# Attention outputs of twelve batches carried through device memory, and the first score pass in 128x32 tiles

## The diff under test

In batches 2 to 13 the copy of bank_o goes to device memory (spill), and comes back in two reads: the numerators as attT, already in the layout that the projection wants, and the denominators as 128x16. VectorE inverts those, a transfer writes them back, another reads each of them 16 times (spread), and VectorE multiplies numerators by them. The first two and last two batches keep the transposes. The rows of w_out, w_proj and b_v are loaded in the new order of heads. In all batches the 128x128 score matmuls of pass 1 become four of 128x32. All timetables are new.

```diff
 SYNC_PLAN = {
...
+    ("spill", 0): (None, None, 323, 408, 463, 571, 677, 771, 963, 1054, 1245, 1403, 1485, 1600, None, None),
+    ("fetch", 0): (None, None, 385, 467, 578, 687, 783, 911, 1064, 1187, 1351, 1504, 1605, 1724, None, None),
+    ("put_back", 0): (None, None, 405, 496, 622, 707, 834, 949, 1096, 1224, 1396, 1531, 1631, 1752, None, None),
+    ("spread", 0): (None, None, 425, 523, 654, 745, 861, 973, 1138, 1242, 1431, 1551, 1652, 1778, None, None),
...
 TENSOR_PLAN = {
...
-    ("scores", 0, 0): (59, 75, 144, 185, 258, 309, 454, 499, 670, 726, 934, 1103, 1246, 1370, 1566, 1667),
-    ("fine_mask", 0, 0): (61, 80, 153, 191, 263, 315, 456, 501, 673, 739, 938, 1110, 1249, 1375, 1568, 1672),
+    ("scores", 0, 0): (53, 74, 129, 157, 279, 318, 430, 484, 637, 768, 853, 952, 1137, 1221, 1439, 1606),
+    ("fine_mask", 0, 0): (55, 82, 131, 158, 281, 321, 442, 485, 645, 772, 856, 961, 1141, 1227, 1442, 1616),
...
-    ("tokens", 0): (173, 250, 306, 378, 464, 639, 715, 892, 974, 1199, 1398, 1459, 1614, 1725, 1805, 1968),
-    ("project", 0): (203, 284, 369, 402, 508, 663, 743, 951, 1053, 1241, 1488, 1550, 1640, 1774, 1860, 2000),
+    ("tokens", 0): (178, 245, None, None, None, None, None, None, None, None, None, None, None, None, 1802, 1911),
+    ("project", 0): (213, 267, 461, 555, 678, 777, 903, 1020, 1177, 1276, 1496, 1599, 1701, 1814, 1858, 1957),
...
 SCALAR_PLAN = {
...
-    ("sums_out", 0): (167, 234, 299, 370, 429, 627, 703, 884, 968, 1179, 1385, 1444, 1607, 1715, 1778, 1962),
+    ("sums_out", 0): (171, 238, 302, 361, 439, 529, 672, 740, 954, 1013, 1236, 1397, 1464, 1580, 1792, 1895),
...
 VECTOR_PLAN = {
...
+    ("normalise", 0): (185, 249, 455, 550, 673, 769, 887, 1006, 1170, 1269, 1459, 1585, 1682, 1812, 1815, 1917),
+    ("invert", 0): (None, None, 400, 490, 605, 706, 819, 946, 1092, 1220, 1387, 1528, 1629, 1748, None, None),
...
 def timetable(plan, n_batches):
 
     numbers = [(turn, step, n * n_batches // len(turns)) for step, turns in plan.items()
-               for n, turn in enumerate(turns)]
+               for n, turn in enumerate(turns) if turn is not None]
     return [(step, k) for _, step, k in sorted(numbers)]
+
+
+def before(batches, k):
+
+    return len([b for b in batches if b < k])
 
 
 def wait(engine, semaphore, count):
...
     NB = x.shape[0]
     NG = NB // 2
     assert NB % 4 == 0
-    CONSTANTS = (3, 3, 4, 3)
+    BY_PE = (0, 1, NB - 2, NB - 1)
+    BY_DMA = tuple(k for k in range(NB) if k not in BY_PE)
+    CONSTANTS = (3, 5, 5, 3)
+    H = P // 2
 
     with ExitStack() as ctx:
         def sb(name, shape, dt=F32):
...
         wu_in = uv[:]
         wv_in = hid[:].rearrange("p k f n -> p k (f n)")
 
+
+        spill_d = [nc.dram_tensor(f"spill_d{i}", (2, 2 * HPU, KT * P), F32) for i in (1, 2)]
+        spill_o = [nc.dram_tensor(f"spill_o{i}", (2, 2, P, KT * P), F32) for i in (1, 2)]
 
         bank_s = [ctx.enter_context(nc.psum_tensor(f"bank_s{i}", [P, 512], F32)) for i in range(2)]
         bank_t = [ctx.enter_context(nc.psum_tensor(f"bank_t{i}", [P, 512], F32)) for i in range(2)]
...
         pv_done = [sem(f"pv_done{i}") for i in (1, 2)]
         o_out = [sem(f"o_out{i}") for i in (1, 2)]
         tok_psum = [sem(f"tok_psum{i}") for i in (1, 2)]
+        spilled = [sem(f"spilled{i}") for i in (1, 2)]
+        den_in = [sem(f"den_in{i}") for i in (1, 2)]
+        den_back = [sem(f"den_back{i}") for i in (1, 2)]
+        gathered = [sem(f"gathered{i}") for i in (1, 2)]
         recip_done = [sem(f"recip_done{i}") for i in (1, 2)]
         normed = [sem(f"normed{i}") for i in (1, 2)]
         attT_psum = [sem(f"attT_psum{i}") for i in (1, 2)]
...
 
                 loads = (
                     [(ident_b[:], ident_bf), (mask_sb[:], masks), (ident_f[:], ident)],
-                    [(bv_col[:], b_v), (wout_sb[:], w_out.rearrange("(k p) n -> p k n", p=P)),
+                    [(bv_col[H * g:H * g + H, :, None], b_v.rearrange("(c r) g -> g r c", c=KT)[g, :, :, None])
+                     for g in range(2)] +
+                    [(wout_sb[H * g:H * g + H], w_out.rearrange("(g c r) n -> g r c n", g=2, c=KT)[g])
+                     for g in range(2)] + [
                      (bout_sb[:], b_out.partition_broadcast(P))],
-                    [(wproj_sb[:], w_proj.rearrange("(k p) n -> p k n", p=P)),
+                    [(wproj_sb[H * g:H * g + H], w_proj.rearrange("(g c r) n -> g r c n", g=2, c=KT)[g])
+                     for g in range(2)] + [
                      (bproj_sb[:], b_proj.partition_broadcast(P)),
                      (gatew_sb[:], gate_w.rearrange("(k p) n -> p k n", p=P)),
                      (iota_sb[:], iota8.partition_broadcast(P))],
...
                 )[n]
                 assert len(loads) == CONSTANTS[n]
                 for dst, src in loads:
-                    sp.dma_start(dst, src).then_inc(consts_in[n], 16)
+                    with nc.allow_non_contiguous_dma(reason="four bytes a row, once"):
+                        sp.dma_start(dst, src).then_inc(consts_in[n], 16)
 
             def stack_ctx(p, part_no):
 
...
                 sp.wait_ge(maxT_out[i], k + 1)
                 sp.dma_start(stacked_rows(name, slice(KS, KS + 2), k, slice(0, HEADS)), negmax_T[i][:])\
                     .then_inc(max_rows[i][k % 2], 16)
+
+            def spill(i, k):
+
+                n = before(BY_DMA, k)
+                sp.wait_ge(o_out[i], k + 1)
+                wait(sp, gathered[i], 32 * (n - 1))
+                sp.dma_start(spill_o[i].ap()[n % 2].rearrange("g p n -> p g n"),
+                             o_sb[:].rearrange("p (g u) n -> p g (u n)", g=2)).then_inc(spilled[i], 16)
+
+            def fetch(i, k):
+
+                n = before(BY_DMA, k)
+                sp.wait_ge(spilled[i], 16 * (n + 1))
+                wait(sp, proj_psum[i], k)
+                rows = spill_o[i].ap()[n % 2].rearrange("g (a v) n -> (g a) v n", v=VW)
+                sp.dma_start(rden[i][:], rows[:, HD].rearrange("r (q h) -> r q h", h=HEADS)).then_inc(den_in[i], 16)
+                sp.dma_start(attT[i][:].rearrange("p t n -> p (t n)"), rows[:, 0:HD]).then_inc(gathered[i], 16)
+
+            def put_back(i, k):
+
+                n = before(BY_DMA, k)
+                sp.wait_ge(recip_done[i], k + 1)
+                sp.dma_start(spill_d[i].ap()[n % 2].rearrange("r (q h) -> r q h", h=HEADS), rden[i][:])\
+                    .then_inc(den_back[i], 16)
+
+            def spread(i, k):
+
+                n = before(BY_DMA, k)
+                sp.wait_ge(den_back[i], 16 * (n + 1))
+                rows = spill_d[i].ap()[n % 2]
+                sp.dma_start(att[i][:].rearrange("p h d -> p (h d)"),
+                             rows[:, None, :].broadcast_to([2 * HPU, HD, KT * P])).then_inc(gathered[i], 16)
 
             for (step, *which), k in timetable(SYNC_PLAN, NB):
                 p, ring = k // 2, k // 2 % 2
...
                     stack_ctx(p, which[0])
                 elif step == "stack_x1":
                     stack_x1(k, which[0])
+                elif step == "spill":
+                    spill(which[0], k)
+                elif step == "fetch":
+                    fetch(which[0], k)
+                elif step == "put_back":
+                    put_back(which[0], k)
+                elif step == "spread":
+                    spread(which[0], k)
                 elif step == "stack_max1":
                     stack_maxima(0, "q", k)
                 elif step == "stack_max2":
...
                 bank = bank_s[u % 2]
                 for a in range(HPU):
                     h = HPU * u + a
-                    pe.matmul(bank[:, a * P:(a + 1) * P], stacked_rows(q, slice(0, KS), k, h),
-                              stacked_rows(kk, slice(0, KS), k, h), start=True, stop=False, skip_group_check=True)
+                    for r in range(P // MB):
+                        rows = slice(MB * r, MB * (r + 1))
+                        pe.matmul(bank[rows, a * P:(a + 1) * P], stacked_rows(q, slice(0, KS), k, h)[:, rows],
+                                  stacked_rows(kk, slice(0, KS), k, h), start=True, stop=False,
+                                  tile_position=(0, MB * r), skip_group_check=True)
                 reader[f"s{u % 2}"] = maxed[i], UNITS * k + u + 1
 
             def fine_mask(i, k, u):
...
                 if u == 0:
                     pe.wait_ge((v_out, val2_ready)[i], k + 1)
                     take("o")
-                    reader["o"] = normed[i], k + 1
+                    reader["o"] = (normed if k in BY_PE else o_out)[i], k + 1
                 pe.wait_ge(masked[i], UNITS * k + u + 1)
                 for a in range(HPU):
                     mm = pe.matmul(bank_o[VW * a:VW * a + VW, u * P:(u + 1) * P],
...
                     mm = pe.transpose(bank_x[:, t * P:(t + 1) * P],
                                       att[i][:].rearrange("p h d -> p (h d)")[:, t * P:(t + 1) * P], ident_f[:])
                 mm.then_inc(attT_psum[i], 1)
```

(154 more changed lines are left out.)

225 lines of the change are left out of this document (74 added, 151 removed), and 6 rows, old and new, of the table SYNC_PLAN.

## What the kernel has to compute

```
def attn(x):                              # 16 heads of 16
    qkv = x @ w_qkv + b_qkv
    q, k, v = heads(split(qkv))
    scores = q @ k.T * 16 ** -0.5
    scores = where(j >= i, scores, -inf)
    out = softmax(scores) @ v
    return out @ w_out + b_out

def xattn(x, ctx):
    scores = heads(x) @ heads(ctx).T * 16 ** -0.5
    scores = where(abs(j - i) > 64, -inf, scores)
    return softmax(scores) @ heads(ctx) @ W_proj.T + b_proj

def ffn(x):
    topv, topi = top_k(x @ gate_w, 2)
    w = softmax(topv)
    Y = (silu(x @ Wu) * (x @ Wv)) @ Wo    # 8 experts of 64
    return sum(take(Y, topi) * w)

x = layernorm(x + attn(x))
x = layernorm(x + xattn(x, ctx))
x = layernorm(x + ffn(x))
```

## Where the time went without the edit

| of the profiled execution | |
|---|---|
| its own time; its span on the slowest core | 352.16 us; 350.3 us |
| spans of the 8 cores | 345.3 to 350.3 us |
| TensorE matmul busy | 330.7 us, 94% |
| VectorE busy | 273.2 us, 78% |
| GpSimd busy | 236.7 us, 68% |
| ScalarE busy | 191.7 us, 55% |
| chain that ended last, share of TensorE | 72% |
| transfers of the two kinds of queue that issue from engines | 39.2 MB, 42.0% of 16 DMA engines' span |
| a 128 KB stack transfer of q, from issue to landing | 2.8 us, median |
| four transposes to tokens (L681), two of the output (L688), all batches | 20.3 and 12.9 us busy |
| pass 1 scores (L626), their masks (L637) | 49.0 and 27.9 us busy |

### One profiled run, no edit

How to read it: one execution, slowest core, us unless ns; L and a number is a source line. 1 busy time by engine, 2 the same in 40 slices (tenths; PEclk the granted TensorE clock), 3 DMA queues, 4 the chain that set the end, 5 groups by cost and what they waited for, 6 DMA issues and landing times.

```text
span 350.3 us, 10640 instructions; the slowest of 8 cores (345.3 to 350.3 us)
## 1 busy us (share of the span) xinstructions
PE 330.7 (94%) x3772; PEld 261.2 (75%) x3772; DVE 273.2 (78%) x621; ACT 191.7 (55%) x457; POOL 236.7 (68%) x456
## 2 busy tenths in 40 slices
PE   8889979899999999999998999999999999999993
PEld 3656667678687788788886888878788877778772
DVE  7977777668777889869887796988787877677764
ACT  2522756547648767364566566645665475445330
POOL 5444587499887598769677766867767886467421
PEclk9996999899999999999999999999999999999999
DMA  6997776576384435334555332252411321200001
GB/s 164 277 216 199 195 200 171 96 206 170 99 207 110 123 87 159 101 83 133 142 159 135 91 95 77 77 139 64 121 32 52 106 61 34 78 2 33 3 15 45
DMA packets 48541, 39.89 MB, mean 114 GB/s; under 512 B 6889, under 2 KB 45929, under 8 KB 48489
## 3 DMA queue, kind: packets, MB, share of 16 engines
q1 hardware_dynamic: 45033, 36.07, 38.5%
q10 hardware_dynamic: 3456, 3.15, 3.5%
HBM read 11.67 MB, written 2.10 MB: 39 GB/s over the span
## 4 chain that ended last, share of the span: by engine, by line
PE 72%; issue 6%; POOL 5%; DVE 5%; DMA 5%; SPq 3%; ACT 2%; POOLq 0%; DVEq 0%; ACTq 0%
PE bank_l L737 11%; PE bank_t L658 7%; PE bank_o L672 7%; PE bank_s L626 7%; PE bank_l L756 7%; PE bank_l L592 5%; PE bank_s L700 4%; PE bank_l L700 4%; PE bank_o L681 4%; PE bank_s L637 3%; PE bank_x L688 2%; PE bank_x L746 2%; PE bank_x L724 2%; DVE negmax L956 2%; DMA xtok_sb<-in_x 2%
## 5 line engine op out<-in xcount | busy, mean ns | idle before, releaser
L956 DVE TENSOR_REDUCE negmax<-bank_s 128x4 f32<-128x512 f32 x128 | 85.6, 682 | 21.1 <-PE bank_s L637 17.0
L874 ACT ACTIVATE probs<-bank_t 128x512 f32<-128x512 f32 x128 | 74.9, 600 | 31.2 <-PE bank_t L658 23.4
L1142 POOL TENSOR_SCALAR_AFFINE_SELECT probs<-probs 128x512 f32<-128x512 f32 x64 | 41.7, 663 | 11.9 <-ACT probs L874 11.8
L672 PE MATMUL bank_o<-probs,val 128*32 128x128 f32 x1024 | 41.8, 276 | 1.4 <-POOL probs L1142 0.8
L1147 POOL TENSOR_SCALAR_AFFINE_SELECT probs<-probs 128x256 f32<-128x256 f32 x64 | 27.7, 433 | 13.3 <-ACT probs L874 13.0
L592 PE MATMUL bank_l<-xT_hl,wqkv_hl 128*128 128x256 f32 x192 | 29.9, 298 | 3.0 <-POOL xT_hl L1186 1.6
L756 PE MATMUL bank_l<-wo_sb,hid 128*128 128x256 f32 x128 | 31.2, 387 | 0.7 <-ACT hid L922 0.7
L1166 POOL TENSOR_TENSOR rstd<-vareps,mhalf 128x1 f32<-128x1 f32 x48 | 28.2, 588 | 4.0
L592 PEld LDWEIGHTS bank_l<-xT_hl,wqkv_hl 128*128 128x128 f32 x192 | 25.2, 195 | 5.5 <-issue 2.5
L1163 POOL TENSOR_SCALAR vareps<-meanvar 128x1 f32<-128x1 f32 x48 | 12.1, 252 | 24.5 <-DVE meanvar L996 24.3
L672 PEld LDWEIGHTS bank_o<-probs,val 128*32 128x32 f32 x1024 | 24.2, 109 | 5.7 <-issue 2.2
(11 more groups left out here) (102 smaller groups left out, 773.5 us busy)
## 6 DMA issues: line engine op xcount, KB each, us to landing
stack_q<-part_q SPq DMA_DIRECT2D x48, 128.0 KB, 2.8
stack_ctx<-part_ctx SPq DMA_DIRECT2D x48, 128.0 KB, 2.9
stack_x<-part_x SPq DMA_DIRECT2D x96, 64.0 KB, 2.0
stack_k<-part_k SPq DMA_DIRECT2D x24, 128.0 KB, 2.7
stack_k<-part_k ACTq DMA_DIRECT2D x24, 128.0 KB, 3.1
xT_sb<-in_xT SPq DMA_DIRECT2D x8, 256.0 KB, 4.7
ctxT_sb<-in_ctxT SPq DMA_DIRECT2D x8, 256.0 KB, 4.1
ctxtok_sb<-in_ctx_tok SPq DMA_DIRECT2D x8, 256.0 KB, 4.1
```

The lines of the kernel that those rows point to most:

```text
L672: mm = pe.matmul(bank_o[VW * a:VW * a + VW, u * P:(u + 1) * P], val[:, k % 4, HPU * u + a, :], probs[:, u, a, :], start=True, stop=True, t ...
L874: act.activation(probs[:, u].rearrange("p a n -> p (a n)"), bank_t[u % 2][:], ACT.Exp, scale=SCALE).then_inc(exped[i], 1)
L956: dve.tensor_reduce(negmax[i][:, HPU * u:HPU * (u + 1)], bank_s[u % 2][:].rearrange("p (a n) -> p a n", a=HPU), AX_X, ALU.max, negate=True ...
L1142: pool.affine_select(out=pr, in_=pr, compare_op=ALU.is_ge, fill=0.0, base=0, pattern=[[0, HPU], [-1, P]], channel_multiplier=1).then_inc(m ...
```

## On the chip

The changed kernel takes 386.66 us (median of four runs, 382.98 to 389.8) against 351.76 us before in the same series.

What follows compares the result with a forecast made beforehand. TensorE was taken to bound the kernel where the change acts: 351.9 - 15.5 (transposes) + 4 (small matmuls) - 2 (fewer steps) + 3 (delayed stacks, reordered start) = 341 us, 8 times in 10 between 333 and 357.

Steps and rivals of the forecast that it cites:

- lie beside TensorE's work of other batches: Batches 2 to 13: 24 round trips of four dependent transfers, 2.8 us each over 11 us, overlap TensorE's other work.
- 3 us allowed for delayed stacks and the reordered start together: Stacks and start: some 12 MB more DMA traffic delays some stacks and the start is reordered, giving back 3 us.
- the trip's latency: Between copying the sums and the projection: 11 us of dependent transfers, with well over 100 places in the new order.
- Removing 24 sets of transposes: TensorE's queue, twelve batches in both attentions: each set removed saves 0.645 us, 15.5 us in all.
- 4 us for the small matmuls: Pass 1 scores: sixteen 32-column matmuls replacing four cost 1.3 us more; 4 us allowed, for loads of weights.
- 2 us back for fewer steps: TensorE: scores and masks together in tiles drop some full-width-to-tile steps of 0.1 us, saving perhaps 2 us.
- the strongest rival: Pass 1 scores at the weighing's pace: sixteen take 0.44 us, kernel about 363 us; slower by over 0.5% had 0.19.

Runs made afterwards that it cites:

- chaining small transfers: The changed kernel with each of the round trips' 120 transfers cut to 16 rows of 64 bytes, order and waits kept: 373.8 us, ratio 1.0608.
- whole issues alone: The changed kernel without round trips, given back 120 full-size transfers between otherwise unused buffers, with no computation step waiting for them: 376.4 us, ratio 1.0652.

## Afterwards

### Why the prediction was wrong

The forecast was 341 us, and the kernel takes 387. **Main cause: the round trips add 120 DMA issues to SyncE's one ordered queue.** With the trips left out and all else of the change kept, the kernel takes 347.8 us; with the 120 issues given back as small transfers that depend on no step of the computation, and on which none depends, it takes 371.4 us. These 23.6 us are the largest part of the 37.3 us that the trips cost (385.1 - 347.8).

- The step that failed is that the trips' transfers "lie beside TensorE's work of other batches", with 3 us allowed for delayed stacks and the reordered start together; the trips cost 37.3 us. The step looked at the DMA engines' share (0.41 in 150 to 250 us) and at landing times, not at the engine that issues. An issue of the trip holds SyncE for 0.40 to 0.65 us (medians); five of them make 2.785 us a trip and 67 us for all 24, in a queue that also issues the stacks of q, ctx and x1 and half of k's. Before, SyncE was early: its three largest waits for what the stacks need, their sources or a free place, came to 30.6, 20.8 and 20.4 us in all. After, the largest such wait is 10.6 us, the stacks queue up behind other issues, and SyncE's queue is 33% of the chain that ended last instead of 3%.
- The remaining 13.7 us of the trips' cost: chaining small transfers adds 2.4 us (about the runs' uncertainty), and making them whole in the chain another 11.3 us, of which 5.0 us show without a chain as well. Three things come with whole transfers in the chain, and no run separates them. The five issues of a trip hold SyncE for 2.785 us instead of 2.16, 15 us in all. The stacks land later: an x1 stack 2.5 us after its issue (median) instead of 2.1. And the trip's latency, which the prediction took to be hidden, was nearly hidden for small transfers and less so for whole ones: VectorE's multiply waited 30.8 us in all for the spread (11.2 with small transfers), and the projections on TensorE 14.7 us for the multiply (2.5 with small ones), more than TensorE waited for stacks (10.6 us).
- The Trainium skill, in "DMA: Bandwidth & Descriptors", section "Rules for kernel authors", says that spreading transfers over several issuing engines brings no bandwidth and only saves the sequencer's time for issuing. That time is what ran short here, by the 23.6 us above. Saving it on SyncE wasn't free: 80 issues of x1's stacks on ScalarE's queue instead cost 19.6 us in the kernel without trips, where they stand in order with the exponentials, for which TensorE then waited 7.2 us in all.
- Removing 24 sets of transposes was to save 15.5 us of TensorE's queue, which with the allowances for tiles (4 us for the small matmuls, 2 us back for fewer steps) left 13.5 us without the transfers. Without the trips the new kernel gains 4.6 us. There TensorE's busy time did fall by 10.7 us (330.7 to 320.0), but its idle time rose by 6.8 us (19.6 to 26.4), of which 3.8 us lie in the first 50 us, whose order is new (busy 39.66 us where it had been 43.49). No run took this apart further.
- The tiles were priced rightly in the matmuls: sixteen take 0.23 us, as four wide ones did, and not the 0.44 us of the strongest rival, which gave 363 us; the kernel came out on the rival's side for another reason. Tiles alone in the old order cost 7.3 us, which 66 more steps between full width and tiles at about 0.1 us each would explain. The new order has 230 such steps where the kernel before has 234, so by that count this cost should hardly arise there, and 2 us were too much to credit for fewer steps; no run measures it in the new order. The Trainium skill, in "TensorEngine Tiling (Array Packing)", section "Key Properties", says that changing the tiling mode drains TensorE; the trace agrees, with 0.62 us instead of 0.43 from the start of four full-width transposes to the next group where that is one in tiles.
- TensorE's clock fell too: the cores' mean granted clock was 0.98 to 1.00 before and 0.93 to 0.97 after, with TensorE idle more often (busy 85.30 us of the 100 from 150 us on, where it was 98.26). Its matmuls, 320.0 us busy in the changed kernel without trips, took 328.2 us with them and 328.1 us with the small issues alone. So some 8 of the 37.3 and of the 23.6 us are not waiting but the same matmuls taking longer; the granted clock of the two profiled cores, 0.975 without trips and 0.953 with the small issues, would account for 7.4 us of it by an estimate, 320.0 x (0.975 / 0.953 - 1).

What stays open: whether the same 120 issues would be free on a queue that has room for them, as no run found one. In the shortened queue of SyncE they cost 3.3 us, but there ScalarE had become a limit and may hide some of it.

### What to carry to other kernels

Count issues per queue before moving work from an engine to DMA: number of transfers times the measured time of an issue, beside what the queue already has and the waits that stand in it. Here a spill of 16 rows held the queue as long as one of 256 KB (0.41 and 0.40 us, medians), so the number counted before the bytes did. When the chain names a queue and the lines are old ones, look for the new lines ahead of them.

### What the runs showed of the hardware

An issue's time on SyncE doesn't follow its bytes: 256 KB of spill took 0.40 us, the 128x16 denominators 0.65 us (medians, changed kernel). The same 128 KB took 0.63 us to issue as the numerators' read and 0.43 us as a read of whole rows of a weight, in the kernel with whole issues alone. Sixteen bf16 matmuls of 32 columns took 0.23 us, as four of 128 did; the step from full width to tiles ahead of them cost extra, 0.62 us instead of 0.43 after four transposes.
